# Second attention's scores as plain fp32 products, taken in pairs of chunks

**Profiler page.** The page is one execution under the profiler, slowest core; times in us unless marked ns, Lnnn a source line. Parts: engine busy times, 40 slices in busy tenths (PEclk is TensorE's granted clock), DMA queues, the critical chain, the costliest instruction groups (busy, mean ns, idle before and its releaser), DMA issues.

```text
span 177.0 us, 3925 instructions; the slowest of 8 cores (176.7 to 177.0 us)
## 1 busy us (share of the span) xinstructions
PE 172.5 (97%) x1600; PEld 137.4 (78%) x1600; DVE 119.5 (68%) x337; ACT 91.9 (52%) x145; POOL 39.9 (23%) x45
## 2 busy tenths in 40 slices
PE   7999999999999999999999999999999999999994
PEld 7788876487877798998999987888788864337993
DVE  0486887789999996849863176865788467796000
ACT  3473565378984699590972425643698700102220
POOL 0007987738850090000400020001000002000000
PEclk9999999999999999999999999999999999999999
DMA  5999999600000593989828999939200079600000
GB/s 158 210 293 329 337 340 223 173 5 2 4 0 0 143 287 99 238 223 311 263 56 228 259 283 306 273 116 220 49 4 4 7 220 265 194 0 0 4 0 17
DMA packets 14387, 27.19 MB, mean 154 GB/s; under 512 B 767, under 2 KB 11441, under 8 KB 13346
## 3 DMA queue, kind: packets, MB, share of 16 engines
q1 hardware_dynamic: 13866, 26.59, 52.8%
q10 hardware_dynamic: 504, 0.35, 1.0%
HBM read 26.88 MB, written 0.06 MB: 152 GB/s over the span
## 4 chain that ended last, share of the span: by engine, by line
PE 91%; DVE 4%; ACT 2%; issue 2%
PE psum L720 15%; PE psum L823 11%; PE psum L1108 6%; PE psum L834 6%; PE psum L1082 6%; PE psum L770 6%; PE psum L1006 6%; PE psum L902 5%; PE psum L916 5%; PE psum L702 5%; PE psum L784 3%; PE psum L732 3%; PE psum L1020 3%; PE psum L853 2%; PE psum L743 2%
## 5 line engine op out<-in xcount | busy, mean ns | idle before, releaser
L474 POOL TENSOR_TENSOR k_r<-k_var,minus_half 125x4 f32<-125x4 f32 x12 | 14.1, 1174 | 19.2 <-DVE k_var L1209 19.1
L720 PE MATMUL psum<-w_hi,ctx_hi 128*125 128x512 f32 x40 | 16.7, 418 | 0.0
L770 PE MATMUL psum<-kT_hi_lo,qT_hi 128*112 128x500 f32 x48 | 16.5, 401 | 0.2
L1253 DVE CUSTOM_DVE_ANT_0 probs<-psum,mask 112x500 f32<-112x500 f32 x24 | 15.7, 674 | 0.4 <-issue 0.4
L720 PE MATMUL psum<-w_hi,ctx_lo 128*125 128x512 f32 x40 | 15.8, 395 | 0.0
L720 PE MATMUL psum<-w_lo,ctx_hi 128*125 128x512 f32 x40 | 15.8, 394 | 0.0
L823 PE MATMUL psum<-probsT,v 125*128 125x224 f32 x64 | 14.3, 357 | 0.0
L559 ACT ACTIVATE k_sq<-k_tok 125x512 f32<-125x512 f32 x12 | 7.6, 633 | 12.2 <-DVE k_tok L1190 12.1
L591 ACT ACTIVATE probs<-probs,s_neg_max 112x1500 f32<-112x1500 f32 x8 | 12.3, 1546 | 2.3 <-DVE s_neg_max L1258 2.3
L489 POOL TENSOR_SCALAR f_w_raw<-f_w_raw,w_scale 128x2048 f32<-128x2048 f32 x3 | 6.7, 2234 | 30.3 <-DVE w_scale L1183 30.3
L597 ACT COPY probsT<-psum 125x448 f32<-125x448 f32 x13 | 6.6, 533 | 13.2 <-PE psum L834 13.2
(11 more groups left out here) (250 smaller groups left out, 402.8 us busy)
## 6 DMA issues: line engine op xcount, KB each, us to landing
e_w<-in_e_w SPq DMA_DIRECT2D x5, 1024.0 KB, 9.2
e_w<-in_e_w SPq DMA_DIRECT2D x6, 768.0 KB, 13.0
wq<-in_L_Wq SPq DMA_DIRECT2D x1, 2048.0 KB, 15.2
wo<-in_L_Wo SPq DMA_DIRECT2D x4, 512.0 KB, 7.4
e_b<-in_e_b SPq DMA_DIRECT2D x2, 748.0 KB, 8.0
e_w<-in_e_w SPq DMA_DIRECT2D x2, 640.0 KB, 12.3
ctx_raw<-in_ctxT SPq DMA_DIRECT2D x5, 250.0 KB, 8.6
w_raw<-in_w_kv SPq DMA_DIRECT2D x4, 256.0 KB, 5.9
```

Source lines behind the costliest of these rows:

```text
L474: pool.tensor_tensor(r, kvar[:, c % SLOTS, :], mhalf[:CH, 0:NKV], ALU.pow).then_inc(kr_ready, 1)
L720: mm = pe.matmul(ps[2 * kv + c % 2][:CH, :], t[:, c // PC, kc, c % PC * CH:(c % PC + 1) * CH], w[:, kc, kv * NKV * HD:(kv + 1) * NKV * HD] ...
L770: mm = pe.matmul(ps[m % 3][:TT, 0:SB], qq[:, 2 * u:2 * u + 2, :].rearrange("p h s -> p (h s)"), kT[:, u // 2, part, n * SB:(n + 1) * SB], ...
L1253: dve.tensor_tensor_reduce(out=probs[:TT, u % 4, n * SB:(n + 1) * SB], in0=ps[m % 3][:TT, 0:SB], in1=mask[:TT, n * SB:(n + 1) * SB], scale ...
```

**Starting point.**

| | us |
|---|---|
| median of 3 runs | 179.82 (179.48 to 180.08) |
| the profiled execution, its own time | 178.84 |
| its span on the slowest core | 177.0 (cores 176.7 to 177.0) |
| PE busy | 172.5 (97%) |
| DVE busy | 119.5 (68%) |
| ACT busy | 91.9 (52%) |
| chain that ended last: PE's share | 91% |

**Computes.**

```python
# x: (8, 56, 256), context: (8, 1500, 256), fp32; NH = 16 heads of HD = 16
q = proj(layernorm(x), Wq, bq); k = proj(ctx, Wk, bk); v = proj(ctx, Wv, bv)
scores = clip(einsum('bhsd,bhtd->bhst', q, k) / sqrt(HD), -50, 50)
scores = clip(where(attend, scores, -1e4), -50, 50)
probs = softmax(scores)
ctx = einsum('bhst,bhtd->bhsd', probs, v)
delta = ctx @ Wo.T + bo       # then layer norm, gate, and a mixture of 34 experts
```

**Modification.** Keys and query blocks of the second attention are written once, in fp32, and multiplied in one plain fp32 product per half and row tile instead of three fp32r passes. VectorE's low parts of the keys, of the queries and of the query blocks are gone. The scores run in pairs (c + 3, c + 4), then the values of c and c + 1, and there are six sets of exponentials instead of four; the two further ones lie over the start of the context area, and ScalarE waits for the last key and value products before it writes there. The copy of the last key block stands one chunk later. The opening products are 38 of 64 columns instead of 10 of 128.

```diff
-ESETS = 4
+ESETS = 6
+ESETS_OF_WO = 3
-WARM = 10
+WARM = 38
...
-            keep_clock(WARM, 7, ones[:, :])
+            keep_clock(WARM, 7, ones[:, 0:TP // 2])
...
+        p_over_ctx = [at(f"p1_{n}", 2 * W0 + (n - ESETS_OF_WO - 1) * 2 * KC * QR, [2, KC * QR])[:, :, :] for n in range(ESETS_OF_WO + 1, ESETS)]
...
             for c in range(NC):
-                if c == 1:
-                    keys1_high(5)
+                if c == 2:
+                    keys1_out(5)
                 act.wait_ge(s1_done, c + 1)
+                if c == ESETS_OF_WO + 1:
+                    act.wait_ge(k1_done, 2 * NSB)
+                    act.wait_ge(v1_done, PAIRS)
                 if c >= ESETS:
                     act.wait_ge(pv1_done, c - ESETS + 1)
...
             def scores1(c):
...
-                passes = [(o, m) for o in range(KC) for m in range(3)]
-                if c == 0:
-                    passes = [(0, 0), (0, 1), (1, 0), (1, 1), (0, 2), (1, 2)]
-                for o, m in passes:
-                    k, qq = ((k1_hi, qb_hi), (k1_lo, qb_hi), (k1_hi, qb_lo))[m]
+                for o in range(KC):
                     if c == 0:
-                        pe.wait_ge((qbh_ready, qbh_ready, qbl_ready)[m], o + 1)
+                        pe.wait_ge(qb_ready, o + 1)
                     for r in range(2):
                         rows = slice(r * TP, (r + 1) * TP)
-                        mm = pe.matmul(ps[2 * (c % PSETS) + r][:CH, o * QR:(o + 1) * QR], k[rows, o, c * CH:(c + 1) * CH],
-                                       qq[rows, o].rearrange("p h s -> p (h s)"), start=m == 0 and (c > 0 or o == 0), stop=m == 2,
-                                       skip_group_check=c == 0)
+                        mm = pe.matmul(ps[2 * (c % PSETS) + r][:CH, o * QR:(o + 1) * QR], k1[rows, o, c * CH:(c + 1) * CH],
+                                       qb[rows, o].rearrange("p h s -> p (h s)"), start=True, stop=True)
...
-            for c in range(NC):
-                if c < NC - PSETS:
-                    scores1(c + PSETS)
+            for c in range(0, NC, 2):
+                for ahead in (c + PSETS, c + PSETS + 1):
+                    if ahead < NC:
+                        scores1(ahead)
                 values1_product(c)
+                values1_product(c + 1)
...
-            def keys1_low(i):
-                o, n = divmod(i, NSB)
-                dve.wait_ge(k1_hi_ready, i + 1)
-                cols = slice(n * SB, (n + 1) * SB)
-                dve.scalar_tensor_tensor(out=k1_lo[:, o, cols], in0=ps[6 + i % 2][:, 0:SB], scalar=bk1[:, o:o + 1],
-                                         in1=k1_hi[:, o, cols].bitcast(F32), op0=ALU.add, op1=ALU.subtract
-                                         ).then_inc(k1_lo_ready, 1)
```

More of the change, by code:

```diff
@@ L185, in flamingo_program @@
         probs = at("probs", 0, [4, S2])
-        k1_hi = at("k1T_hi", 0, [KC, S2], F32R)
-        k1_lo = at("k1T_lo", CW, [KC, S2], F32R)
+        k1 = at("k1T", 0, [KC, S2])
         h = at("e_h", 0, [HE])
@@ L193, in flamingo_program @@
         wo = at("wo", 0, [2, 2, HPG, H])
-        qb_hi = at("q1_blocks_hi", 0, [KC, HR, S], F32R)
-        qb_lo = at("q1_blocks_lo", KC * QR, [KC, HR, S], F32R)
-        p = [at(f"p1_{n}", (n + 1) * 2 * KC * QR, [2, KC * QR])[:, :, :] for n in range(ESETS - 1)]
+        qb = at("q1_blocks", 0, [KC, HR, S])
+        p = [at(f"p1_{n}", (n + 1) * 2 * KC * QR, [2, KC * QR])[:, :, :] for n in range(ESETS_OF_WO)]
         w2t = at("e_w2_tail", 4 * KC * QH, [2, H])
@@ L210, in flamingo_program @@
         q_lo = at("qT_lo", NH * S, [NH, S], F32R)
-        q1_hi = at("q1T_hi", 0, [KC, S], F32R)
-        q1_lo = at("q1T_lo", KC * S, [KC, S])
+        q1 = at("q1T", 0, [KC, S])
         d = at("e_delta", H, [P])
@@ L230, in flamingo_program @@
         p.append(at("p1_last", 0, [2, KC * QR])[:, :, :])
+        p += p_over_ctx
         at = area("area_oT", NH * TP)
@@ L322, in flamingo_program @@
                 "butterflies_done", "hadamard_done", "zq_ready", "zT_done", "zT_copied", "down_done"))
-        (k1_done, k1_hi_ready, k1_lo_ready, v1_done, v1_copied, ones1_set, q1_done, q1_ready, bv1_ready, qbh_ready, qbl_ready,
+        (k1_done, k1_ready, v1_done, v1_copied, ones1_set, q1_done, q1_ready, bv1_ready, qb_ready,
          m_ready, pairs_set, sums_ready, mean_done, d_bounded, d_finite, s1_done, exp1_done, p1_ready, pv1_done, oc_set, oc_ready,
@@ L326, in flamingo_program @@
             sem("l1_" + n) for n in (
-                "k_done", "k_hi", "k_lo", "v_done", "v_copied", "ones_set", "q_done", "q_ready",
-                "bv_ready", "q_blocks_hi", "q_blocks_lo", "mask_ready", "pairs_set", "sums_ready", "delta_mean", "delta_bounded", "delta_finite", "scores_done", "exp_done", "p_ready", "values_done",
+                "k_done", "k_ready", "v_done", "v_copied", "ones_set", "q_done", "q_ready",
+                "bv_ready", "q_blocks", "mask_ready", "pairs_set", "sums_ready", "delta_mean", "delta_bounded", "delta_finite", "scores_done", "exp_done", "p_ready", "values_done",
                 "o_set", "o_ready", "wo_done"))
@@ L624, in values1_out, with keys1_out @@
                          ps[3][:CH, :].rearrange("p (c h d) -> p c h d", c=2, d=D1)).then_inc(v1_copied, 1)
-            def keys1_high(i):
+            def keys1_out(i):
                 o, n = divmod(i, NSB)
                 act.wait_ge(k1_done, i + 1)
-                act.activation(k1_hi[:, o, n * SB:(n + 1) * SB], ps[6 + i % 2][:, 0:SB], ACT.Identity, bias=bk1[:, o:o + 1]
-                               ).then_inc(k1_hi_ready, 1)
+                act.activation(k1[:, o, n * SB:(n + 1) * SB], ps[6 + i % 2][:, 0:SB], ACT.Identity, bias=bk1[:, o:o + 1]
+                               ).then_inc(k1_ready, 1)
             values1_out(0)
-            keys1_high(0)
+            keys1_out(0)
             act.wait_ge(xqt_done, 1)
@@ L643, in _ @@
                 act.copy(iT[:, 2 * m:2 * m + 2, 1, :], inter_columns(m)[:, :, 1, :]).then_inc(it_copied, 1)
-            keys1_high(1)
+            keys1_out(1)
             act.preload_act_table(ACT.Exp)
             values1_out(2)
-            keys1_high(2)
+            keys1_out(2)
             values1_out(3)
@@ L652, in _ @@
                          ).then_inc(zt_copied, 1)
-            keys1_high(3)
+            keys1_out(3)
             values1_out(4)
@@ L660, in _ @@
                 act.wait_ge(q1_done, o + 1)
-                act.activation(q1_hi[:, o, :], ps[4 + o][:, 0:S], ACT.Identity, bias=bq1[:, o:o + 1]).then_inc(q1_ready, 1)
-            keys1_high(4)
+                act.activation(q1[:, o, :], ps[4 + o][:, 0:S], ACT.Identity, bias=bq1[:, o:o + 1]).then_inc(q1_ready, 1)
+            keys1_out(4)
             values1_out(5)
@@ L912, in keys1 @@
                 elif first == 0:
-                    pe.wait_ge(k1_lo_ready, i - 1)
+                    pe.wait_ge(k1_ready, i - 1)
                 for kc in range(first, last):
@@ L992, in scores1 @@
             def scores1(c):
-                pe.wait_ge(k1_lo_ready, NSB + c // CPB + 1)
+                pe.wait_ge(k1_ready, NSB + c // CPB + 1)
                 if c >= PSETS:
                     pe.wait_ge(exp1_done, c - PSETS + 1)
-                passes = [(o, m) for o in range(KC) for m in range(3)]
-                if c == 0:
-                    passes = [(0, 0), (0, 1), (1, 0), (1, 1), (0, 2), (1, 2)]
-                for o, m in passes:
-                    k, qq = ((k1_hi, qb_hi), (k1_lo, qb_hi), (k1_hi, qb_lo))[m]
+                for o in range(KC):
                     if c == 0:
-                        pe.wait_ge((qbh_ready, qbh_ready, qbl_ready)[m], o + 1)
+                        pe.wait_ge(qb_ready, o + 1)
                     for r in range(2):
                         rows = slice(r * TP, (r + 1) * TP)
-                        mm = pe.matmul(ps[2 * (c % PSETS) + r][:CH, o * QR:(o + 1) * QR], k[rows, o, c * CH:(c + 1) * CH],
-                                       qq[rows, o].rearrange("p h s -> p (h s)"), start=m == 0 and (c > 0 or o == 0), stop=m == 2,
-                                       skip_group_check=c == 0)
+                        mm = pe.matmul(ps[2 * (c % PSETS) + r][:CH, o * QR:(o + 1) * QR], k1[rows, o, c * CH:(c + 1) * CH],
+                                       qb[rows, o].rearrange("p h s -> p (h s)"), start=True, stop=True)
                 mm.then_inc(s1_done, 1)
@@ L1038, in _ @@
             scores1(2)
-            for c in range(NC):
-                if c < NC - PSETS:
-                    scores1(c + PSETS)
+            for c in range(0, NC, 2):
+                for ahead in (c + PSETS, c + PSETS + 1):
+                    if ahead < NC:
+                        scores1(ahead)
                 values1_product(c)
-            pe.wait_ge(k1_lo_ready, 2 * NSB)
+                values1_product(c + 1)
+            pe.wait_ge(k1_ready, 2 * NSB)
             pe.wait_ge(bv1_ready, 1)
@@ L1354, in _ @@
```

(9 more changed lines are left out.)

**After the run.** Change in run time: +9.0%.

The changed kernel takes 195.85 us (median of 4 runs, 195.84 to 195.87) against 179.65 us before: a ratio of 1.0904, 95% interval 1.0882 to 1.0926. It is 16.2 us slower.

What follows compares the result with a forecast made beforehand. TensorE was taken to bound the kernel, at the opening into the first projections and in the second attention's loop. Sum: 179.8 + 6.6 - 0.4 - 0.5 = 185.5 us, expected between 179.8 and 187.5.

Steps and rivals of the forecast that it cites:

- The direction: Whole kernel: slower than before, with a chance of 0.78; faster 0.16, within 0.3% 0.06.
- the clock during the opening: Opening products: 24 records at 0.21 us and 52 at 0.11, so the opening ends near 12.0 us, 6.6 later.
- The term with the wrong sign: First projections: the first two products, 0.85 us together at 1.2 GHz before, win back 0.4 us.
- The small term: Second attention: plain scores cost about 0.1 us a chunk, pairs save changes; -0.5 us in all, at most -1.5.

**Why the prediction was wrong.**

**What was right.** The direction, and its reason: TensorE's chain leads from the opening straight into the first projections, nothing later has room, and the work taken off VectorE buys nothing. Between its first scores and its output projection the second attention takes 18.60 us after the change, 18.59 before. Also right was that a product of few columns isn't short. At 1.2 GHz the opening's records, with 128 columns of weights each, start 0.21 us apart whether 128, 64 or 32 columns move; at 2.4 GHz they start 0.11 us apart with 128 columns, and so do the query products, with weights of the same size and 56 moving columns. That the weight load sets this spacing is an inference from what stayed the same; no run changed the weights. The Trainium skill, in "TensorE: Matmul & The Clock Gate", section "LDWEIGHTS (loading the stationary operand)", gives a weight load's time in ns as its number of columns over 1.2, by which 128 columns are an estimated 107 ns. By that rule, the trace agrees where TensorE is at 2.4 GHz (112 ns from record to record); at 1.2 GHz it shows twice as much (213 ns).

**The step that failed: the clock during the opening.** The prediction took the clock to rise about 5 us into the opening, as in the kernel before, and had 24 records at 0.21 us and 52 at 0.11: 6.6 us more. It read that time from a trace with 128 moving columns, and carried it over to products of fewer columns. In the changed kernel all 76 records ran at 1.2 GHz, on all eight cores, and the opening grew by 11.8 us (first projection at 17.5 us instead of 5.7). Against the forecast that is 5.2 us too little.

**The term with the wrong sign.** The same step made the first projections a gain: their first two products were to run at 2.4 GHz instead of 1.2 and win back 0.4 us. The clock was still at 1.2 GHz when the projections began. It rose between 20.4 and 28.6 us, at times that differ by core, and the stretch from the first projection to the third chunk of keys grew from 7.7 us on the slowest core before to between 8.9 and 12.8 by core. The time is the slowest core's, so that is 5.1 us more.

**What shows it.** The main cause of the 16.2 us is the opening of 38 products of 32 columns: TensorE stayed at 1.2 GHz through all of it, and it is long, since each of its 76 records takes 0.21 us at that clock however few columns move. Put alone into the kernel before, it gave 195.67 us, the whole loss; taken out of the changed kernel, it left 179.87. With 38 products of 128 columns instead the kernel took 185.63 us (one run), since the clock rose within the opening. With 10 products of 32 columns it took 184.41, against 179.87 with 10 of 128: the opening was as short as ever, and the late clock by itself cost 4.5 us. The prediction's 185.5 is close to the time with 128 columns, because its sum was that of an opening that raises the clock. That it is so close is in part luck: it forecast 5.7 us above a base of 179.8, and that kernel took 6.4 us more than the 179.24 measured beside it. Why products of 32 and 64 columns leave the clock low was not looked into.

The Trainium skill, on the same page, section "What's actually happening", says that the warm-up budget is a matter "of time, not a number of matmuls". Here time alone didn't do it, and the measurement decides: 16.4 us of products without a gap, of 32 or of 64 columns, left TensorE at 1.2 GHz, while 38 products of 128 columns at the same spacing of 0.21 us brought it to 2.4 GHz at 4.2 to 6.8 us of the span.

**The columns.** The prediction counted 64 columns a product where there are 32, from TP = 64 halved. That isn't what failed: with 64 columns the kernel took 194.55 us.

**The small term.** The attention was to give 0.5 us and gave nothing. Plain fp32 scores cost 0.1 us a chunk, as forecast (with the pairs undone an iteration took 1.47 us against 1.36), and the pairs brought it to 1.31. The blocks of scores take 0.95 us for one chunk, 1.71 for two and 2.47 for three, which is 0.76 a chunk and 0.19 for the change into scores, both as forecast. What was too large is the saving. It was to be four or five changes with a similar part at the way back; the chain has four fewer, and the way back is 0.13 us (the values take 0.52 us for one chunk, 0.91 for two). Four times 0.32 is 1.3 us, which is what 12 chunks at 0.1 us cost. From the first to the last score it is 14.8 us either way.

**What stays open.** With the opening restored, 0.6 us of loss remain (ratio 1.0035). The two profiled executions differ by 0.95 us on core 7's chain: 0.28 by the third chunk of keys, since the clock had risen later, which varies by core with 128 columns as well; 0.09 up to the first scores; and 0.58 in the attention, nearly all of it in the last values product. On core 7, TensorE stops there for 0.32 us after the sixth of 16 records. The same code behind 28 more opening products doesn't stop there, and behind 10 products of 32 columns it does. There a 16 KB transfer of instructions lands 1.0 us before the stop; in the kernel before and the whole change it lands 2.5 us or more before that point. So late instructions are the likely cause, which isn't shown. None of the three parts was isolated.

**What to carry to other kernels.**

Products that are there only to raise TensorE's clock should look like the work that raised it in a trace; cutting their width and making up for it by their number can lose on both counts, in length and in clock. Read the clock from the spacing of products of known width, here 0.43 or 0.23 us for 512 columns, and on every core, since the slowest one sets the time. Splitting an operand for three fast passes or doing one plain fp32 product was an even trade in this attention (18.60 us against 18.59), in which the number of changes between two kinds of product decided as much as the passes.

**What the runs showed of the hardware.**

- Back-to-back fp32 products of 32 or 64 moving columns over 128 by 128 weights never brought TensorE from 1.2 to 2.4 GHz in 16.4 us, on any of eight cores. Products of 128 columns did, from the same spacing of 0.21 us, at 4.2 to 6.8 us of the span.
- After an opening of 32 columns the clock took between 3 and 11 us of projection work to rise, after 10 products as after 38, at moments that differ by core in one execution: with 38 products, spans of 190.0 to 193.9 us, where the kernel before had 176.7 to 177.0.
- The granted clock of the profile was 1.00 in these stretches at either level, with pairs of 512-column products 0.86 us apart and 0.46 us apart.
- The same attention code took 18.60 us or 18.74 to 19.17 us between its first scores and its output projection, by the number of opening products ahead of it on TensorE (38 or 10). In the slower case a 16 KB instruction transfer lands 1.0 to 1.6 us before the sixth record of the last values product ends, on every core; in the faster one 2.8 to 3.8 us before.
